# Splitting the bias of a 1x1 projection in three steps inside a convolution loop

### What does this kernel compute?

```python
def layer0(x):                       # x is already group-normalized
    key = softmax(einsum('bchw,oc->bohw', x, K_w) + K_b, over pixels)   # 49 maps
    f = einsum('bcn,bnk->bck', x, key)                # a 7x7 filter per channel
    f = conv1_w @ relu(layernorm(conv0_w @ f + conv0_b)) + conv1_b
    return depthwise_conv(x, f, pad=3)
def layer1(x):
    A  = WA @ x + bA                                  # the bias of this change is
    Bm = softmax(WB @ x + bB, over channels)          # b1 = [bA, bB, bV],
    Vm = softmax(WV @ x + bV, over channels)          # 384 values
    return WR @ ((A @ Bm.T) @ Vm) + bR
x = x + layer0(group_norm(x)); x = x + layer1(group_norm(x))
```

### Which lines change?

The bias is split one piece at a time. The call in the front is gone; the three pieces are made in the convolution, behind the builds of packs 6, 7 and 8 of the first image. The working copies lie in the buffer that later takes the projection's weights, no longer in `XS` and `F0`. The instructions on the bias are the same ten. TensorE's wait on `b1_split`, ahead of the first matmul with `B1P`, stays where it is.

```diff
+BIAS_AT = (6, 7, 8)
...
-            def split_bias():
-
-                left = XS[:, 3 * 2 * C:3 * 2 * C + 2 * QKV].bitcast(F32)
-                h = F0[:, :, :].rearrange("p t k -> p (t k)")[:, 0:QKV // 2].bitcast(F16)
-                ch.after(v.tensor_scalar(left, B1[:, :], W_SCALE, None, ALU.mult))
-                for p in range(PIECES):
-                    row = slice(32 * p, 32 * p + 1)
-                    ch.after(v.tensor_copy(h, left))
-                    ch.step(v.tensor_copy(B1P[row, :], h[row, :]))
-                    ch.after(v.tensor_tensor(left, left, h, ALU.subtract))
-                v.sem_inc(b1_split, 1)
+            def split_bias(p):
+
+                left, h = W1f[:, 0, :], W1f[:, 1, :].bitcast(F16)[:, 0:QKV]
+                row = slice(32 * p, 32 * p + 1)
+                if p == 0:
+                    ch.after(v.tensor_scalar(left, B1[:, :], W_SCALE, None, ALU.mult))
+                ch.after(v.tensor_copy(h, left))
+                ch.step(v.tensor_copy(B1P[row, :], h[row, :]))
+                ch.after(v.tensor_tensor(left, left, h, ALU.subtract))
+                if p == PIECES - 1:
+                    v.sem_inc(b1_split, 1)
...
                 low0(*DVE_ODD_PIECE)
                 v.wait_ge(weights_in, 16 * 7)
-                split_bias()
                 for j in range(4):
                     logits(0, j)
...
                 for k in range(PACKS):
                     build(k)
                     t, n = divmod(k, PPT)
+                    if i == 0 and k in BIAS_AT:
+                        split_bias(BIAS_AT.index(k))
```

### What did one profiled run look like?

One profiled execution on the slowest core, in us unless ns is written; L12 is line 12 of the kernel. 1 busy time (PEld: TensorE's weight loads), 2 busy tenths in 40 slices (PEclk: granted clock), 3 DMA queues, 4 the chain that ended last, 5 costly groups with the idle time before them and its releaser, 6 DMA issues.

```text
span 864.6 us, 19880 instructions; the slowest of 8 cores (852.2 to 864.6 us)
## 1 busy us (share of the span) xinstructions
PE 624.1 (72%) x8068; PEld 517.0 (60%) x8068; DVE 612.2 (71%) x1059; ACT 378.9 (44%) x881; POOL 266.2 (31%) x224
## 2 busy tenths in 40 slices
PE   0323384678776896969988677299877687959988
PEld 0223284678776895537643467199876687537643
DVE  5777856444866978889968764555685969887457
ACT  1874352122213356477688654022212355658520
POOL 3658505000303121753257502300201321644210
PEclk9986587699898898989989879599998899979999
DMA  8825212698979594849339996399969495100027
GB/s 279 292 110 218 108 42 62 176 244 186 253 194 213 134 240 113 299 147 329 127 105 298 321 315 224 82 255 206 280 173 250 124 228 141 56 0 2 1 96 293
DMA packets 133628, 155.99 MB, mean 180 GB/s; under 512 B 42912, under 2 KB 108960, under 8 KB 127904
## 3 DMA queue, kind: packets, MB, share of 16 engines
q1 hardware_dynamic: 90752, 122.47, 47.0%
q10 hardware_dynamic: 42784, 32.24, 14.8%
HBM read 83.37 MB, written 71.30 MB: 179 GB/s over the span
## 4 chain that ended last, share of the span: by engine, by line
DVE 34%; PE 32%; DMA 10%; ACT 10%; issue 6%; SPq 4%; ACTq 2%; POOL 2%; DVEq 0%; POOLq 0%
PE bank L1648 10%; PE bank L1674 9%; DVE X L1345 6%; DVE TW L1334 5%; DMA XS<-normalized 4%; DVE N L1334 4%; DVE ST L1162 4%; PE bank L1747 4%; ACT N L870 4%; DVE N L1119 3%; SPq L546 3%; PE bank L1573 3%; DMA convolved<-YS 2%; PE bank L1592 2%; DVE N L1131 2%
## 5 line engine op out<-in xcount | busy, mean ns | idle before, releaser
L1648 PE MATMUL bank<-XS,TW 128*128 128x120 f16 (+1 forms) x2304 | 152.3, 234 | 64.5 <-DVE TW L1334 32.0
L1648 PEld LDWEIGHTS bank<-XS,TW 128*128 128x128 f16 x2304 | 147.6, 106 | 67.7 <-issue 41.5
L958 ACT ACTIVATE YS<-bank,SCM 128x128 f32<-128x128 f32 x256 | 72.7, 366 | 226.6 <-PE bank L1648 161.2
L1648 PE MATMUL bank<-XS,N 128*128 128x120 f16 (+1 forms) x2304 | 139.2, 223 | 18.7 <-DVE N L1334 16.9
L1674 PE MATMUL bank<-N 128*128 128x384 f16 x768 | 146.0, 339 | 7.2 <-ACT XS L987 5.6
L1648 PEld LDWEIGHTS bank<-XS,N 128*128 128x128 f16 x2304 | 135.0, 100 | 20.2 <-issue 19.3
L1674 PEld LDWEIGHTS bank<-N 128*128 128x128 f16 x768 | 77.4, 101 | 55.5 <-issue 9.1
L720 POOL TENSOR_TENSOR X<-X,YN 128x1024 f32<-128x1024 f32 x8 | 25.9, 3255 | 231.4 <-DMA YN<-convolved 231.4
L1334 DVE COPY TW<-RAW 32x1536 f16<-32x1536 f16 x88 | 52.0, 591 | 57.3 <-PE bank L1648 41.2
L839 ACT ACTIVATE N<-X,NRM 128x512 f32<-128x512 f32 (+1 forms) x96 | 73.1, 805 | 31.1 <-issue 10.1
L1334 DVE COPY N<-RAW 32x1536 f16<-32x1536 f16 x88 | 66.7, 758 | 23.9 <-PE bank L1648 20.5
(11 more groups left out here) (157 smaller groups left out, 1027.1 us busy)
## 6 DMA issues: line engine op xcount, KB each, us to landing
XS<-normalized SPq DMA_DIRECT2D x64, 288.0 KB, 5.7
X<-x SPq DMA_DIRECT2D x16, 1024.0 KB, 16.2
convolved<-YS ACTq DMA_DIRECT2D x64, 256.0 KB, 5.1
YN<-convolved ACTq DMA_DIRECT2D x56, 256.0 KB
RAW<-filters SPq DMA_DIRECT2D x160, 60.0 KB, 4.2
normalized<-N SPq DMA_DIRECT2D x4, 2304.0 KB, 8.8
normalized<-N SPq DMA_DIRECT2D x8, 1152.0 KB, 16.8
layer<-X SPq DMA_DIRECT2D x4, 2048.0 KB, 14.0
```

The source lines that it names most:

```text
L958: act.activation(YS[:, s, at], bank[k % B_RING][:, at], ACT.Copy, scale=SCM[:, n:n + 1]).then_inc(ys_ready, 1)
L1648: mm = pe.matmul(o, lhs, rhs, start=(n == 0 and wl == 0 and xl == 0), stop=(n == len(blocks) - 1 and wl == 1))
```

### How long did it take before?

| | us |
|---|---|
| median of 3 runs (lowest, highest) | 878.39 (870.93, 878.59) |
| the profiled execution, its own time | 866.34 |
| its span on the slowest core (range over cores) | 864.6 (852.2 to 864.6) |
| VectorE busy in the span | 612.2 (71%) |
| TensorE busy in the span | 624.1 (72%) |
| GpSimd busy in the span | 266.2 (31%) |
| share of the chain that ended last: VectorE, TensorE, DMA | 34%, 32%, 10% |

### Faster or slower?

The edit saved 1.1% of the run time.

The changed kernel takes 867.37 us (median of 20 runs) against 876.31 us for the kernel before (also 20 runs, so this median is steadier than that of the three runs known ahead). The ratio is 0.9885 with a 95% interval of 0.985 to 0.992: about 10 us, between 7 and 13. It leaves out the executions in which the cores of one die ran longer at a lower granted clock, while the medians take in all, so the two differ a little.

What follows compares the result with a forecast made beforehand. VectorE alone was taken to set the pace in the first image's front. A 10.4 us lead, less 1 us taken back, left about 9.3 us; less 0.3 for the pieces, 878.4 - 9.0 = 869.4 us; predicted 869, between 861 and 876.

Steps and rivals of the forecast that it cites:

- The first readout starts near 80.9 us and the readouts move ahead by 9.1 us: Front of the first image: without the split, the four logits readouts keep their 1.35 us pace and start about 9.1 us earlier.
- The reason given, that they come out of PSUM: Logits readouts: coming out of PSUM, they run at their usual 0.57 and 0.8 us beside GpSimd's pass, without inheriting its wait.
- The diagonal no longer waits, 1.3 us: Diagonal at 97.02 us, 1.51 us long: 9 us earlier GpSimd is idle, saving another 1.3 us, lead 10.4 us.
- The last two subtractions collide with GpSimd's second round, 1 us back: Softmax: its last two subtractions, due near 94 us, wait for GpSimd's round still starting at 93.13 us; 1 us taken back.
- Behind that, all steps are released by the one before: From the softmax to the convolution: each step releases the next, so about 9.3 us of lead reach the convolution.
- the 9.3 us forecast at the convolution: Lead expected to reach the convolution, after the diagonal's gain and the 1 us taken back for the softmax's last two subtractions.
- The pieces cost 0.3 us: Convolution: pieces of 1.65, 1.28 and 1.28 us nearly all fit VectorE's idle time before builds 7 and 8; 0.3 us charged.
- The way to the other side: Convolution: pieces overrun their gaps, delay builds, the lead is lost at DMA waits; all 4.2 us come on top, 882.6 us.

### Why was the prediction right, and which terms were off?

The kernel became faster by 1.15% (0.8 to 1.5%) with the split of the bias moved out of the front. The forecast was 869 us, 9.0 us less; the median is 867.37 us, 8.9 us under that of the kernel before, and the ratio makes it 10 us. The chances (0.50 for faster by over 1%, 0.46 for within 1%) did not choose between the two sides of 1%, and the interval does not either. The mechanism was right; that the size came out so close is partly luck, as the sum left out a gain of 3.4 us and losses of 2.1 us that nearly offset each other.

The main cause: the split of the bias stood on VectorE between the last low half and the first readout of the logits, and everything behind waits for that readout. It took 10.3 us there, while the first quarter of the logits was ready after about 1.4 us (with the split gone VectorE waits 1.42 us for it). Of the 10.3 us only 4.2 are its own instructions; the other 6 are waits for GpSimd (the copy of one row of the bias took 4.00 us, against 0.25 us with GpSimd held back), which was passing over the filter weights at that time. In the convolution the same instructions take 4.0 us, in gaps in which VectorE waits for TensorE anyway. The first build of the convolution starts 10.8 us earlier on the mean of the cores (156.2 to 145.4 us): to the 9 us at the readout come waits for GpSimd that the softmax behind it no longer meets, less what it meets anew.

Point by point:

- "The first readout starts near 80.9 us and the readouts move ahead by 9.1 us": it starts at 80.80 us, and the maximum behind them 9.1 us earlier on the cores read, 8.5 us on the mean of all. That they would not wait for GpSimd held as well: 0.57 and 0.85 us each beside its passes. The reason given, that they come out of PSUM, fits only the first instruction of each; the reduction behind it reads the SBUF copy.
- "The diagonal no longer waits, 1.3 us": 0.24 us in place of 1.51.
- "The last two subtractions collide with GpSimd's second round, 1 us back": the mechanism was right, the size was not. They took 3.82 us, and 2.0 us of the lead went. The larger omission stands just ahead of it: the first subtraction of the softmax had itself waited for GpSimd before (3.94 us, on all cores) and now ran free (0.57 us), 3.4 us of gain that the sum left out.
- "Behind that, all steps are released by the one before": nearly. TensorE ran 5.9 us at 1.2 GHz after its wait for the sum of the softmax, against 2.6 us before the change, and 1.1 us went there. The length of the wait alone does not set this: with GpSimd held back until the split was done, TensorE waited 2.5 us at the same place and ran on at a granted clock of 1.00. These three terms (+3.4, -1.0 more, -1.1) turn the 9.3 us forecast at the convolution into 10.6, and 10.8 were measured.
- "The pieces cost 0.3 us": nothing that can be seen. With the pieces left out altogether, the build of pack 8 did not start earlier (185.0 us against 183.8; differences of about 1 us are not resolved), and with all three in one gap only the next build was late, by 2.4 us, and the one after it on time (184.0 us).
- The way to the other side, in which delayed builds eat the lead, did not come: VectorE still had 0.20 us to wait behind the first piece.

Two kernels separate the parts of the hold. With the split where it was and only GpSimd told to start after it, the split took 4.2 us, the first build began at 143.9 us and the kernel needed 0.9887 (0.982 to 0.9955) of the time before: as much as the change brought. The wait between the engines can thus be taken away at either end. But this kernel did not gain by the split alone: the two low halves ahead of it no longer waited either (2.26 us in place of 5.60). With the change they still wait (5.56 us). Both changes together were not tried; by the 1.4 us from the end of the low halves to the first readout it would start near 78.1 us in place of 80.8, an estimate from these rows. With the split put behind the readouts, still in the front, it no longer waited either, but its 4.2 us stayed on the path (the maximum started 4.1 us later than with the change) and pushed more of the softmax's subtractions into GpSimd's next round (the sum of the softmax 7.2 us later); the first build came 3.1 us earlier only, and the time was the same (1.0017, 0.9983 to 1.0052).

The Trainium skill, in "SBUF — State Buffer", section "Who interferes with whom", says that VectorE's copies, casts and tensor_scalar in their two-port modes and GpSimd share a pair of ports, that whichever issues first holds it for its whole instruction and the other blocks, and that tensor_reduce never contends on trn2. The trace agrees here: in the kernel before, the cast at 80.85 us took 1.92 us beside GpSimd's 1.89 us, the row copy 4.00 us beside 4.06 us, and the reductions of the readouts 0.81 to 0.85 us with or without GpSimd.

What stays open: the 3.1 us of lead that the split behind the readouts still had at the first build are not found in its time, whose interval allows at most 1.5 us. In the profiled execution this lead shrinks within the convolution, to 1.3 us at the build of pack 16 and 1.0 us at that of pack 24. With the change 10.8 us at the first build are 9.7 us at pack 16 and 8.9 us at pack 24. What the lost part goes to was not tried, and differences of about 1 us between two profiled executions are not resolved.

### What carries over to other kernels?

A long duration in the trace is not the price of an instruction: compare it with its other occurrences (4.00 and 0.25 us for the same row copy) and look at what the neighbour engine does in the same microseconds. When work is moved, redo this for all the instructions behind it, since each lands beside another part of the neighbour's work: here one wait of 3.4 us vanished and one of 2.7 us appeared (3.82 us for two subtractions that take 0.56 us each when free), in instructions that the change did not touch. One-off preparation went unnoticed here in gaps of a loop in which its engine waits anyway (1.2 to 1.5 us at a time), and when all 4 us of it overran a gap of 1.7 us, the next gap, of 6 us, took up the rest. Moving the work was also not the only way: holding back the neighbour until the short work was done brought as much.

### What did the runs show of the hardware?

With the split behind the readouts, VectorE's tensor_tensor with both inputs in SBUF (one of the softmax's subtractions) waited for GpSimd's in-place float32 pass (93.60 to 98.96 us) until 97.65 us only, and the next one, at 98.05 us, ran in its usual 0.56 us, still inside that pass as recorded. With the change, too, the last two subtractions were done at 97.50 us, 0.8 us before the recorded end of the same pass (98.33 us). By these records the wait of a tensor_tensor ended before GpSimd's instruction did. A tensor_scalar on VectorE (the 49x49 diagonal, before the change) waited until 98.53 us for a pass that ended at 98.50 us. GpSimd's recorded spans are rough, so this may be the record as well as the chip.

GpSimd seems to wait for VectorE too: its first scaling pass took 6.05 us where it began beside VectorE's low halves, and 5.37 us where it began after the split. GpSimd's three passes over the same 128x2048 elements differ more than I had expected: 5.4 us for float32 scaled in place, 1.9 us for the cast, 4.1 us for the subtraction.
